# Expert layer 1 of a two-layer language tower: a different set of tiles behind which the eight passes of the leftover pieces run

### What is the reference?

```python
...
router_logits = x @ gate_w.T
probs = jax.nn.softmax(router_logits.astype(jnp.float32), axis=-1)
topw, sel = jax.lax.top_k(probs, TOP_K)
topw = topw / jnp.sum(topw, axis=-1, keepdims=True)
combine = jnp.sum(jax.nn.one_hot(sel, E, dtype=x.dtype) * topw[..., None], axis=1)
gu = jnp.einsum('th,efh->etf', x, gate_up_w)
gate, up = (gu[..., :F], gu[..., F:])
hact = up * jax.nn.gelu(gate, approximate=False)
expert_out = jnp.einsum('etf,ehf->eth', hact, down_w)
out = jnp.einsum('eth,te->th', expert_out, combine)
...
h = h + _L1_ffn_ref(_layernorm(h, axis=-1), L1_ffn_gate_w, L1_ffn_gate_up_w, L1_ffn_down_w)
```

### What was edited?

The list of tiles behind which the passes run.

The eight passes of the pieces run behind tiles 3, 6, 9, 12, 15, 18, 21 and 24 in place of 2, 5, 8, 12, 15, 18, 22 and 25. Everything that is placed by this list goes along: the loads of the units, the three products of a pass, the scaling of the quads, and the place of the six adds of the quads among GpSimd's adds.

```diff
@@ -55,7 +55,7 @@
 NQUAD = -(-QUARTERS // 4)
 NR1 = NFULL + NQUAD
 UNIT = KD * 2 * P + D
-PASS_AT = (2, 5, 8, 12, 15, 18, 22, 25)
+PASS_AT = (3, 6, 9, 12, 15, 18, 21, 24)
 UNIT_SLOTS = 15
 FULL_WORDS = -(-NFULL // 4)
 N_TAB = FULL_WORDS + NQUAD
```

### What does the profiler show before the change?

The page is one execution under the profiler, slowest core; times in us unless marked ns, Lnnn a source line. Parts: engine busy times, 40 slices in busy tenths (PEclk is TensorE's granted clock), DMA queues, the critical chain, the costliest instruction groups (busy, mean ns, idle before and its releaser), DMA issues. The chain is left out here.

```text
span 1308.5 us, 21982 instructions
## 1 busy us (share of the span) xinstructions
PE 1192.3 (91%) x7630; PEld 694.2 (53%) x7631; DVE 694.1 (53%) x1338; ACT 517.1 (40%) x1031; POOL 226.8 (17%) x246
## 2 busy tenths in 40 slices
PE   3989999999999989799988999857999999999991
PEld 2612333323333235455544433537889988889991
DVE  6797888878888507666666678571111111111110
ACT  1516777767777763133324644321111111111110
POOL 5020000000000002156550000003121221221222
PEclk9968999999999999899998999968999999999996
DMA  4546403303300022322216000558777977797552
GB/s 129 155 130 187 58 3 50 50 12 41 51 2 1 3 65 110 117 69 80 78 55 209 1 2 2 206 178 303 286 291 291 361 285 288 278 367 282 168 149 24
DMA packets 61224, 177.26 MB, mean 135 GB/s; under 512 B 9153, under 2 KB 31105, under 8 KB 55747
## 3 DMA queue, kind: packets, MB, share of 16 engines
q1 hardware_dynamic: 36790, 119.72, 27.8%
q10 hardware_dynamic: 12672, 34.61, 7.0%
q0 software_dynamic: 11664, 21.61, 7.0%
HBM read 153.28 MB, written 23.54 MB: 135 GB/s over the span
## 5 line engine op out<-in xcount | busy, mean ns | idle before, releaser
L589 DVE TENSOR_REDUCE NM<-banks 128x1 f32<-128x1024 f32 x256 | 300.3, 1217 | 59.8 <-PE banks L635 59.0
L569 ACT ACTIVATE arena<-banks 128x512 f32<-128x512 f32 x512 | 266.5, 603 | 98.5 <-PE banks L666 96.6
L1788 PE MATMUL banks<-arena 128*128 128x128 f32 x2048 | 236.1, 276 | 1.2 <-DVE arena L1741 1.2
L1788 PEld LDWEIGHTS banks<-arena 128*128 128x128 f32 x2048 | 233.5, 193 | 1.4 <-issue 1.4
L635 PE MATMUL banks<-arena 96*128 96x512 bf16 x512 | 169.1, 403 | 5.5 <-DVE NM L589 2.0
L1741 DVE TENSOR_TENSOR arena<-arena,banks 128x1024 f32<-128x1024 f32 x32 | 39.1, 1221 | 225.5 <-PE banks L1788 225.5
L666 PE MATMUL banks<-arena 99*128 99x512 bf16 x512 | 152.7, 384 | 3.9 <-issue 2.6
L675 PE MATMUL banks<-arena 128*32 128x512 f32 x1024 | 145.2, 607 | 0.0
L1245 POOL DMA_INDIRECT arena<-rows,row_ids x36 | 35.3, 979 | 488.1 <-DVE arena L1698 247.8
L1804 PE MATMUL banks<-arena 128*128 x512 | 118.0, 381 | 0.8 <-DVE arena L1723 0.8
L666 PEld LDWEIGHTS banks<-arena 99*128 99x128 bf16 x512 | 40.2, 97 | 130.5 <-DVE NM L589 73.9
(11 more groups left out here) (253 smaller groups left out, 1326.0 us busy)
## 6 DMA issues: line engine op xcount, KB each, us to landing
arena<-in_gu SPq DMA_DIRECT2D x32, 2048.0 KB, 10.4
arena<-qk_parts SPq DMA_DIRECT2D x96, 128.0 KB, 5.6
h<-in_units ACTq DMA_DIRECT2D x30, 384.0 KB, 9.3
xw<-in_units ACTq DMA_DIRECT2D x30, 384.0 KB, 9.4
xT<-in_units ACTq DMA_DIRECT2D x28, 384.0 KB, 10.5
arena<-in_dn SPq DMA_DIRECT2D x8, 1024.0 KB, 8.7
qk_parts<-arena SPq DMA_DIRECT2D x16, 384.0 KB, 3.0
arena<-in_w SPq DMA_DIRECT2D x1, 4608.0 KB, 18.2
```

Source lines behind the costliest of these rows:

```text
L569: nc.scalar.activation(mem.e[:, u % 4, j * N:(j + 1) * N], mem.ps[:, pair_of(unit_mod(s, qb, u)).start + j, :], ACT.Exp).then_inc(exp_done, 1)
L589: nc.vector.tensor_reduce(mem.NM[:, qb, mb:mb + 1], mem.ps[:, pair, :], AX.XY, ALU.max, negate=True).then_inc(ms_free, 1)
L1788: ins = nc.tensor.matmul(at, mem.gu[:, i % 2, k, f * P:(f + 1) * P], xgT[:, i % 2, k, :], start=(k == 0), stop=(k == KD - 1))
```

### What were the times without the change?

| | |
|---|---|
| time, median of 3 runs | 1313.51 us (1311.83 to 1315.51) |
| time of the profiled execution | 1310.32 us |
| its span | 1308.5 us |
| TensorE matmuls busy (PE) | 1192.3 us, 91% of the span |
| VectorE busy (DVE) | 694.1 us, 53% |
| ScalarE busy (ACT) | 517.1 us, 40% |
| GpSimd busy (POOL) | 226.8 us, 17% |
| moved by DMA | 177.26 MB, 135 GB/s over the span |

### What did the forecast say?

TensorE, almost without a gap from about 900 us, and GpSimd's queue of adds past its last matmul were taken to bound the layer; 1313.5 - 2.0 - 4.5 = 1307.0 us, range 1302.5 to 1312.

### Faster or slower?

The kernel needs nearly the same time, 0.43% less.

The change takes 1305.84 us (median of 20 runs, 1299.0 to 1314.03), against 1312.38 us (20 runs, 1306.57 to 1319.18) for the kernel before in the same comparison: a ratio of 0.9957 with a 95% interval of 0.994 to 0.9975. By that ratio it is 5.6 us faster; the two medians differ by 6.5 us. The profiled execution took 1305.89 us, with a span of 1304.1 us. GpSimd's adds are again the last to end.

A forecast was written before the change was run, and what follows sets the result against it.

The forecast's parts named there:

- What sets the end: At the layer's end, GpSimd's queue of adds, each waiting for the one before, sets the end, not TensorE's products.
- The wait ahead of the first pass: TensorE's idle 2.04 us before the first pass's products, waiting for its units, should go with one tile more: -2.0 us.
- One add out of the queue: At the end, the quads' six adds start behind tile 25 instead of 26, moving one add out of GpSimd's queue: -4.5 us.
- The middle: Between first pass and end, passes every third tile need no more of the DMA queues than before: counted as nothing.

### Why was the prediction right, and what it left out?

The change made the kernel 5.6 us faster (ratio 0.9957, 0.994 to 0.9975), where 6.5 us were forecast. The main cause, by the two profiles, is the chain of GpSimd's adds to the output, in which one add fewer is left when TensorE ends: the last add started 12.1 us after the last product in place of 16.0 us. The second cause is a wait of TensorE for the units (the weights of the leftover pieces) ahead of the first pass: it is gone, and TensorE's products take 1.8 us less.

- **What sets the end.** The forecast said that the layer ends with a queue of adds, each waiting for the one before, and not with the products. Shown: with three of the six adds of the quads (the leftover pieces, four to a quad) left out, and nothing else changed, the last add started 1.4 us after the last product, and the kernel took 0.987 of the time before. Each add waits because GpSimd waits for the landing of the one before. The Trainium skill, in "DMA: Bandwidth & Descriptors" under "Rules for kernel authors", asks for this wait between accumulating DMAs on the same bytes, since otherwise an addition can be lost. The traces agree that each add waits, about 3 us of idle time between two of them, and no run here shows what would be lost without it.

- **The wait ahead of the first pass, forecast at 2.0 us.** Right: the wait of 2.0 us is gone, and the stretch from the first gate/up product to the last down product fell from 392.8 to 391.0 us, by 1.8 us. Before, the last unit of the first pass landed at 925.1 us and the pass started at 925.19; after, the unit had landed 2.9 us ahead of the pass. With the first three passes moved alone that stretch was 390.5 us; with the last two alone it was 393.3 us, and the wait of 2.0 us was there. One tile more of work for TensorE is enough for the units to land, although the DMA engines are as full in that stretch as before (a share of 1.00).

- **One add out of the queue, forecast at 4.5 us.** The mechanism was right, and the size nearly so: 3.9 us by the two profiles. One add of 4.4 to 4.5 us did leave the queue, but counted from the layer's first product the queue's adds began 1.3 us earlier, and TensorE's end came 1.8 us earlier, so that 0.5 us of the gain is counted with the products. What counts is the place of these adds, one whole tile earlier, and not that the loads are earlier: with the passes of the change and only those adds put back by one tile, the queue was 16.5 us again.

- **What the forecast left out.** It treated the length of the queue as a function of the place of the adds alone. It also hangs on a race. An add issued 1.31 us ahead of the last 2 MB load of weights held the next add up for 10.5 us; issued 1.52 us ahead of it, the same add let the next one go after 4.5 us. With the first three passes moved alone, the old place of the quads' adds gave 12.0 us for this reason, where 16 were expected. Forcing the race both ways shows it in the traces: that kernel with the add held until after the load showed 16.8 us, and the kernel before with its last load 1.2 us later showed 13.0 us. In the profiles of before and of the change alike an add was caught beside this load, so the 3.9 us between the two compare like with like.

- **The middle, forecast at nothing.** Nearly right: TensorE's waits in the layer are at the same lines as before, 9.5 us in all then and 7.8 us after the change. But the pass behind tile 24 now waits 0.4 us for its last unit, and 0.2 to 0.4 us in every kernel that has its last pass there.

- **What stays open.** How many executions of the kernel before get the short queue can't be told from single traces. The time of the kernel before with its later load (1.0008, 0.9985 to 1.0031) doesn't show the 3 us that its trace does. And the change with only the quads' adds put back by one tile took 0.9969 (0.9946 to 0.9992), some 4 us less than the kernel before, where its profile has only 1.0 us less. The split of the 5.6 us into 1.8 and 3.9 is therefore that of the profiled executions; the medians alone don't resolve it.

### What carries over to other kernels?

When serialized DMAs outlast the engine that bounds a stage, count how many are still to be issued when that engine ends, and by which line of the program each could be issued earlier; each one moved forward is worth up to its full interval (here 4.5 us), and moving the compute that feeds it only helps by letting it be issued earlier. Read the first use of a load at a stage's start in the same way: one more tile of work placed ahead of it hid a wait of 2 us, while the last pass, moved one tile forward, got a wait of 0.4 us. And before a trace's single long interval is carried into a sum, see what else was issued within a microsecond or two of it, since a small shift may put it on the other side.

### What did the runs show of the hardware that was not expected?

An indirect add of 128 rows of 1 KB, issued at about the same time as a 2 MB load (8 to 10 us from issue to landing), either goes through in 4.5 us or takes about as long as the load. By the start of the two issues, a lead of 0.1 to 1.4 us was too little in five traces (the next add came 9.4 to 11.2 us later), and a lead of 1.5 or 2.6 us was enough in two (4.5 and 4.6 us); issued 1.8 us behind the load, in the eighth, it took 8.1 us. The Trainium skill, in "DMA: Bandwidth & Descriptors" under "Queues, rings and completion order", says that each DMA engine takes the queues that have work in turn, a packet at a time. The traces agree in so far as an add beside the load is slowed, by some 4 to 7 us; how the packets took their turns, no run here shows.
